# Linear attention with experts: denominators summed by block-diagonal ones and inverted on VectorE channel by channel

## The edit

The weights and the moving operand of the sums change places: 128x128 block-diagonal ones are the weights and `qz` moves, so each denominator comes out once for each channel of its head, channels on partitions, 512 columns a pair. VectorE clamps them out of PSUM into `den_all` and inverts them in place, 256 columns a tile, at the end of the tile's step. The widening, the transposes and the copy out of PSUM go. The scores of the next tile wait for the clamp.

```diff
--- before.py
+++ after.py
@@ -315,9 +315,7 @@
     krow = [sb(f"krow{n}", [P, 2, E]) for n in range(2)]
     A = [sb(f"A{n}", [P, 4, 4, P]) for n in range(2)]
     S = sb("S", [P, EC, P])
-    den, den_rec = sb("den", [P, 2, H]), sb("den_rec", [P, 2, H])
-    den_wide = sb("den_wide", [P, 2 * H, D])
-    den_all = [sb(f"den_all{n}", [P, 2, EC, P]) for n in range(2)]
+    den_all = [sb(f"den_all{n}", [P, EC, 2 * P]) for n in range(2)]
     o = [sb(f"o{n}", [P, EC, P]) for n in range(2)]
     o_hi = [sb(f"o_hi{n}", [P, EC, P], F32R) for n in range(2)]
     o_lo = [sb(f"o_lo{n}", [P, EC, P], F32R) for n in range(2)]
@@ -442,7 +440,7 @@
                 wait(pe, "q_spread", pairs(b, p))
                 wait(pe, "sc_masked", tiles(b, i - 1))
                 wait(pe, "sc_copied", tiles(b, i - 1))
-                wait(pe, "den_out", pairs(b, (i + 1) // 2 - 1))
+                wait(pe, "den_ok", pairs(b, (i + 1) // 2 - 1))
                 for c in range(EC):
                     for j in range(4):
                         r = slice(32 * j, 32 * j + 32)
@@ -464,19 +462,10 @@
             def denominators(b, p):
                 wait(pe, "qz_done", pairs(b, p))
                 wait(pe, "sc_masked", tiles(b, 2 * p))
-                for t in range(2):
-                    for c in range(EC):
-                        mm = pe.matmul(pS4[:, 0, t * H + c * HC:t * H + (c + 1) * HC], qz[p % 2][:, c, t * P:t * P + P], blocks[:, :, 0],
-                                       start=t == 0 and c == 0, stop=True, skip_group_check=True)
+                for c in range(EC):
+                    mm = pe.matmul(pS4[:, 0, c * 2 * P:(c + 1) * 2 * P], blocks[:, :, :].rearrange("p h v -> p (h v)"), qz[p % 2][:, c, :],
+                                   start=True, stop=True)
                 mm.then_inc(s["den_done"], 1)
-
-            def spread_denominators(b, p):
-                wait(pe, "den_widened", pairs(b, p))
-                for t in range(2):
-                    for c in range(EC):
-                        mm = pe.transpose(pS4[:, 0, (t * EC + c) * P:(t * EC + c) * P + P],
-                                          den_wide[:, t * H + c * HC:t * H + (c + 1) * HC, :].rearrange("p h d -> p (h d)"), ident[:, :])
-                mm.then_inc(s["den_spread"], 1)
 
             def sums(b, i):
                 p, t = (i % TB) // 2, i % 2
@@ -548,7 +537,6 @@
                         h2_transpose(b - 1, u, free)
                     if not last:
                         if i % 2 == 0:
-                            spread_denominators(b, p)
                             qk(b, p + 1, 0, "q_done", ("h32_done", pairs(b, p + 1)))
                         else:
                             v(b, p + 1)
@@ -652,11 +640,6 @@
                             elu_parts(b, p + 1, "k_done", ek, rk, ("k_done_el", pairs(b, p)), "k_parts")
                             norm(b, p + 2)
                             spread_q(b, p + 1, tiles(b, i - 2))
-                        else:
-                            wait(act, "den_inv", pairs(b, p))
-                            wait(act, "den_spread", pairs(b, p - 1))
-                            act.activation(den_wide[:, :, :], den_rec[:, :, :].rearrange("p t (h o) -> p (t h) o", o=1).broadcast_to([P, 2 * H, D]),
-                                           ACT.Copy).then_inc(s["den_widened"], 1)
                     if not behind(1):
                         lead_o(b, i - 1)
                     if 4 <= i and not first:
@@ -667,9 +650,6 @@
                         norm2(b - 1, i - 3)
                     if not last:
                         if i % 2 == 0:
-                            wait(act, "den_spread", pairs(b, p))
-                            wait(act, "o_done", tiles(b, 2 * p - 3))
-                            act.activation(den_all[p % 2][:, :, :, :].rearrange("p t c l -> p (t c l)"), pS4[:, 0, :], ACT.Copy).then_inc(s["den_out"], 1)
                             elu_parts(b, p + 1, "q_done", eq, rq, ("q_el", pairs(b, p)), "q_parts")
                         else:
                             v_rows(b, p + 1, i)
@@ -800,10 +780,12 @@
 
             def invert(b, p):
                 wait(dve, "den_done", pairs(b, p))
-                dve.tensor_scalar(den[:, :, :], pS4[:, 0, 0:2 * H].rearrange("p (t h) -> p t h", t=2), DEN_MIN, None, ALU.max).then_inc(s["den_ok"], 1)
-                wait(dve, "den_ok", pairs(b, p))
-                wait(dve, "den_widened", pairs(b, p - 1))
-                dve.reciprocal(den_rec[:, :, :], den[:, :, :]).then_inc(s["den_inv"], 1)
+                dve.tensor_scalar(den_all[p % 2][:, :, :], pS4[:, 0, :].rearrange("p (c l) -> p c l", c=EC), DEN_MIN, None, ALU.max).then_inc(s["den_ok"], 1)
+
+            def reciprocals(b, i):
+                part = den_all[i // 2 % 2][:, :, i % 2 * P:(i % 2 + 1) * P]
+                wait(dve, "den_ok", pairs(b, i // 2))
+                dve.reciprocal(part, part).then_inc(s["den_inv"], 1)
 
             def body(b, first, last):
                 for i in range(2 if last else TB):
@@ -816,7 +798,6 @@
                                           causal[:, :].rearrange("p (o l) -> p o l", o=1).broadcast_to([P, 4, P]), ALU.mult).then_inc(s["sc_masked"], 1)
                         if i % 2 == 0:
                             split(b, p + 1)
-                            invert(b, p)
                     if i == 2 and not first:
                         wait(dve, "mv2", tiles(b - 1, TB - 1))
                         dve.tensor_copy(mean2_kept[:, :, :], mean2[:, :, :]).then_inc(s["mean2_kept"], 1)
@@ -839,17 +820,21 @@
                     if not behind(1):
                         j = i - 1
                         wait(dve, "num_done", tiles(b, j))
-                        wait(dve, "den_out", pairs(b, j // 2))
+                        wait(dve, "den_inv", tiles(b, j))
                         wait(dve, "ohi", tiles(b, j - 2))
-                        dve.tensor_tensor(o[j % 2][:, :, :], pN[:, 0, :, :], den_all[j // 2 % 2][:, j % 2, :, :], ALU.mult).then_inc(s["o_done"], 1)
+                        dve.tensor_tensor(o[j % 2][:, :, :], pN[:, 0, :, :], den_all[j // 2 % 2][:, :, j % 2 * P:(j % 2 + 1) * P], ALU.mult).then_inc(s["o_done"], 1)
                         wait(dve, "st_done", tiles(b, j))
                         dve.tensor_tensor(S[:, :, :], pSt[:, 0:EC * P].rearrange("p (c n) -> p c n", c=EC),
                                           blocks[:, :, :].rearrange("p (o h) v -> p o (h v)", o=1).broadcast_to([P, EC, P]), ALU.mult).then_inc(s["state_out"], 1)
                         if i % 2 == 0 or last:
                             rest_o(b, j)
+                    if i % 2 == 0 and not last:
+                        invert(b, p)
+                        reciprocals(b, i)
                     if i % 2 and not last:
                         sum_k(b, p + 1)
                         rest_o(b, j)
+                        reciprocals(b, i)
                     if i == 2 and not first:
                         wait(dve, "mean2_kept", b)
                         wait(dve, "xn2_done", pairs(b - 2, PB - 1, 2))
```

## What the kernel has to compute

```python
# q, k = elu(.) + 1 per head; chunks of the sequence carry S and Z
attn = einsum('bhld,bhmd->bhlm', qi, ki) * causal
num  = einsum('bhlm,bhme->bhle', attn, vi) + einsum('bhld,bhde->bhle', qi, S)
den  = attn.sum(-1) + einsum('bhld,bhd->bhl', qi, Z)
S, Z = S + einsum('bhmd,bhme->bhde', ki, vi), Z + ki.sum(axis=2)
...
out  = num / maximum(den, 1e-6)[..., None]     # then @ W_out.T
```

## The kernel as it stood

| what | value |
|---|---|
| median of 3 runs | 1450.98 us (1450.01 to 1450.99) |
| the profiled execution's own time | 1449.86 us |
| its span in the trace | 1448.3 us |
| PE / PEld / DVE / ACT / POOL busy | 1310.5 / 1106.8 / 702.2 / 721.1 / 721.6 us |
| first and last clamped denominators | start at 47.6 and 596.6 us |
| `den_wide` (ACT) | 0.63 us, 32 times |
| `den_all` (ACT, out of PSUM) | 0.59 us, 32 times |

### One profiled run, no edit

How to read it: one execution, slowest core, us unless ns; L and a number is a source line. 1 busy time by engine, 2 the same in 40 slices (tenths; PEclk the granted TensorE clock), 3 DMA queues, 4 the chain that set the end, 5 groups by cost and what they waited for, 6 DMA issues and landing times. The chain is left out here.

```text
span 1448.3 us, 31682 instructions
## 1 busy us (share of the span) xinstructions
PE 1310.5 (90%) x10043; PEld 1106.8 (76%) x10044; DVE 702.2 (48%) x1504; ACT 721.1 (50%) x1290; POOL 721.6 (50%) x570
## 2 busy tenths in 40 slices
PE   4798989999999999959799699999999999969997
PEld 2686878888888887848587588888888877858886
DVE  3577776666676666645365422222122212216666
ACT  2575767777777777654355233333333333313332
POOL 1222635363636353551468486657565854225664
PEclk8899999999999999969999899999999999989999
DMA  6700110211102020052354553555453544223443
GB/s 212 248 2 2 33 64 24 73 36 58 64 30 90 4 94 0 29 138 73 106 166 160 202 167 132 179 172 179 151 174 130 188 137 167 73 88 104 146 144 116
DMA packets 97055, 157.69 MB, mean 109 GB/s; under 512 B 7512, under 2 KB 75096, under 8 KB 96864
## 3 DMA queue, kind: packets, MB, share of 16 engines
q1 hardware_dynamic: 61584, 98.91, 20.6%
q0 software_dynamic: 11008, 33.57, 7.2%
q10 hardware_dynamic: 24400, 24.39, 5.3%
HBM read 103.85 MB, written 52.99 MB: 108 GB/s over the span
## 5 line engine op out<-in xcount | busy, mean ns | idle before, releaser
L1849 POOL TENSOR_TENSOR w_hi<-raw,nought 128x1024 fp32r<-128x1024 f32 x62 | 117.3, 1892 | 153.4 <-DMA raw<-in_rw 142.4
L711 POOL TENSOR_SCALAR_AFFINE_SELECT A<-A 128x1536 f32<-128x1536 f32 x64 | 102.7, 1604 | 146.8 <-ACT A L643 146.7
L1989 DVE TENSOR_TENSOR r_prod<-r_U,r_act_g 128x512 f32<-128x512 f32 x84 | 58.1, 692 | 233.9 <-ACT r_act_g L1947 233.9
L1904 PE MATMUL r_D<-w_down,LG 128*128 x672 | 159.1, 380 | 1.5 <-ACT LG L1961 1.5
L1947 ACT ACTIVATE r_act_g<-r_G 128x512 f32<-128x512 f32 x84 | 50.2, 597 | 213.6 <-PE r_U L91 213.6
L1851 POOL TENSOR_TENSOR w_lo<-raw,w_hi 128x1024 fp32r<-128x1024 f32 x62 | 147.5, 2379 | 4.9
L1904 PEld LDWEIGHTS r_D<-w_down,LG 128*128 128x128 f32 x672 | 121.1, 190 | 15.1 <-issue 2.1
L1284 POOL DMA_INDIRECT slot_rows<-f_sw_raw,slot_i x64 | 69.1, 1080 | 67.9 <-DVE slot_i L1397 35.2
L691 POOL TENSOR_TENSOR qz<-qT,k_sums 128x512 f32<-128x512 f32 x33 | 43.2, 1310 | 106.4 <-DVE k_sums L772 106.4
L1983 DVE TENSOR_TENSOR x_lo<-r_X,x_hi 128x256 fp32r<-128x256 f32 x84 | 35.6, 425 | 121.9 <-ACT x_hi L1938 121.9
L643 ACT ACTIVATE A<-pS 128x1536 f32<-128x1536 f32 x64 | 92.2, 1440 | 0.0
(11 more groups left out here) (277 smaller groups left out, 3843.9 us busy)
## 6 DMA issues: line engine op xcount, KB each, us to landing
raw<-in_rw SPq DMA_DIRECT2D x64, 512.0 KB, 5.4
w_down<-in_rw SPq DMA_DIRECT2D x32, 512.0 KB, 3.8
slot_rows<-X SPq DMA_DIRECT2D x24, 512.0 KB, 6.3
r_rows<-slot_rows ACTq DMA_DIRECT2D x44, 256.0 KB, 2.9
slot_results<-LG ACTq DMA_DIRECT2D x42, 256.0 KB, 2.9
X<-in_x SPq DMA_DIRECT2D x8, 1024.0 KB, 12.2
f_sw_raw<-h_rows POOLq DMA_DIRECT2D x16, 512.0 KB, 4.5
out<-s_res SPq DMA_DIRECT2D x16, 512.0 KB, 3.2
```

The source lines that it names most:

```text
L711: pool.affine_select(out=a, in_=a, compare_op=ALU.is_ge, fill=0.0, base=0, pattern=[[0, 12], [1, P]], channel_multiplier=-1).then_inc(s["s ...
L1849: pool.tensor_tensor(w_hi[:, slot, w], raw[k][:, w], nought[:, :].broadcast_to([P, W3]), ALU.add).then_inc(w_lead, 1)
L1904: mm = pe.matmul(pD[:, 0:E], aT[k % 2][:, j, :], w_down[:, bass.ds(slot, 1), j * E:(j + 1) * E].rearrange("p a w -> p (a w)"), start=j == ...
```

## Expected

TensorE, 94% busy, was taken to bound the attention stage at 17.65 us a pair; VectorE would become the bound, adding 6 us over some 23 pairs and 18 us over nine: +24 us, 1475 us, range 1446 to 1500 us.

## On the chip

The kernel now needs 5.0% more time.

| | before | after |
|---|---|---|
| median (us) | 1450.99, 4 runs, 1450.01 to 1451.66 | 1523.43, 4 runs, 1519.37 to 1530.05 |
| profiled execution (us) | 1449.86, span 1448.3 | 1521.03, span 1519.4 |
| ratio after to before | | 1.0498, 95% interval 1.0478 to 1.0519 |
| first to last clamp of denominators, start (us) | 47.6 to 596.6 = 549.0 | 47.4 to 673.5 = 626.1 |

The kernel is 72 us slower, and the stretch that counts is the one from the first to the last clamp: 77.1 us more over the 31 intervals between pairs. The stages behind the attention give some 5 us back.

The account below looks back on a forecast made before the run.

Parts of the forecast that it names:

- VectorE becomes the bound, +24 us: Attention stage: VectorE at about 17.9 us a pair overtakes TensorE, adding 6 us over some 23 pairs and 18 over nine.
- VectorE's waits: Attention stage: self-waits and waits for ScalarE and TensorE add at least 1.5 us a pair to VectorE's 16.2 us.
- The inversion at 2.15 us: VectorE, attention stage: one inversion of 256 columns takes about 2.15 us, at 8 ns a column and about 0.1 us fixed.
- TensorE down to 16.8 us a pair: Attention stage: without transposes and their wait, and with new matmuls of 0.7 to 1.4 us, TensorE could fall to about 16.8 us.
- The other side: Attention stage: VectorE hides 1.7 us inversions in its waits, TensorE's 0.9 us a pair returns, 1425 to 1440 us; faster: 0.20.

## Review

### Why the prediction was wrong

**The cause.** From the first to the last clamp of denominators, which is the stage of attention, the changed kernel takes 77.1 us more than the kernel before, and two further kernels divide them. Inversions of 256 columns cost 44.0 us (584.2 us with them, 540.2 with 32 columns a tile inverted and the other 224 left as they are, both free of instruction reloads). Reloading TensorE's loop costs 41.9 us (626.1 us, against 584.2 with the loop shifted by 128 instructions). All the rest of the change saves 8.8 us (540.2 against 549.0). So the slowdown has two main causes of about one size, the inversions on VectorE and the loop's new place in TensorE's program. Each figure compares one profiled execution with another and holds to a few microseconds: from the ninth clamp on, where all five returns to the loop's head lie, the reloads cost 45.1 us (467.9 against 422.8), while in the eight intervals ahead of it, where there is no return, the shifted kernel took 3.2 us longer.

**The step that failed: nothing in the sum stood for the program's place.** The prediction named TensorE as what bounds the stage before the change (94% busy), rightly, and summed operations and waits to +24 us, 1475 us, at most 1500. It held no term for fetching instructions, which put that cost at nothing; it was 41.9 us. The change removed 128 instructions ahead of TensorE's loop over batches, whose start moved from 76 to 204 instructions into a packet of 256; at each of five returns to its head nine packets were then fetched again and TensorE stood still for 7.8 us. That is shown both ways: 128 idle increments ahead of the changed kernel's loop take the instruction packets from 82 to 37 and the stage from 626.1 to 584.2 us; the same increments in the kernel before take them from 38 to 83 and the stage from 549.0 to 595.2 us. This step alone put the time out of the range: without the reloads it would be about 1483.5 us, an estimate (1495.0 measured with the increments, less the 11.5 us by which they delay the start).

The Trainium skill, "Runtime: NRT & Kernel Launch", section "Instruction fetch mechanics", says that instructions are refilled in 16 KiB blocks of 256, that TensorE's memory holds 2048, and that a taken branch to a target outside a two-page window forces a fetch before execution goes on. The packets here agree (0.62 MB in 38), and so does a pause at the branch back. A window of two pages does not agree: in the kernel before, the loop of 1,624 instructions lies in seven packets, and its five returns fetched none again (38 packets in all). The loop has 1,560 instructions after and 1,624 before, fewer than 2048 both times; it is held in one place and fetched anew in the other, the shorter one too. Which rule draws the line is open: the two loops that were held begin 76 instructions into a packet and the two that were fetched anew 204, but their ends moved as well (164 and 100 instructions into a packet against 228 and 36).

**VectorE becomes the bound, +24 us: right in direction, too small in the steady batches.** The prediction put 18 us on nine pairs of the first two batches, which hold eight and where VectorE also takes moments, and 6 us on the rest. With the loop shifted, the first eight intervals between pairs take 161.4 us against 147.2 before, +14.2, and the other 23 take 422.8 against 401.8, +21.0. The term that was mis-sized is VectorE's waits. For a steady pair the prediction set 16.2 us of VectorE's work and at least 1.5 us of waits against 17.65 us; it wrote 17.9 us for their sum, which is 17.7, so the 6 us came from 0.2 us a pair that no row gives. With the loop shifted a steady pair takes 18.4 us (422.8 / 23), and VectorE is busy 82% from 210 to 510 us: 15.0 us of work and 3.3 us of waits. So VectorE is not full, yet TensorE waits, as the inversion stands in VectorE's order ahead of short operations that TensorE needs. In the changed kernel:

```profile
318.48 0.40 DVE L779 TENSOR_TENSOR o_lo<-o,o_hi 128x256 fp32r<-128x256 f32 x1
...
318.80 1.75 DVE L788 RECIPROCAL den_all<-den_all 128x256 f32<-128x256 f32 x1
...
320.46 0.63 DVE L797 TENSOR_TENSOR A<-pS,causal 128x512 f32<-128x512 f32 x1
...
321.14 1.22 PE L466 MATMUL pS<-qz,blocks 128*128 128x256 f32 x2 [1.02 <-DVE A L797]
```

The mask of the scores starts when the inversion ends, and TensorE's sums wait 1.02 us for it. With the loop shifted, TensorE's waits on VectorE's mask, clamp and keys from 210 to 510 us are:

```profile
PE pS L468 <- DVE A L799: 12.2, 9, 3.3
PE pS L449 <- DVE den_all L785: 8.8, 7, 1.4
PE pS L449 <- DVE kT L736: 6.5, 4, 1.6
```

27.5 us over 16 pairs, 1.7 us a pair, which is more than the whole loss of 0.9 us a pair (21.0 / 23). The cost of the inversions can also be seen without the rest of the change: two of them a pair, added to the kernel before, lengthen its stage by 45.4 us.

**The inversion at 2.15 us: too dear.** It takes 1.75 us. With 0.353 us for 32 columns this is 6.2 ns a column and about 0.15 us fixed; the prediction took 0.1 us fixed and 8 ns a column. The size erred toward slower, so it hid part of the shortfall: two inversions are 3.5 us a pair, not 4.3, and still cost more than was summed.

**TensorE down to 16.8 us a pair: over-valued.** With inversions of 32 columns a pair takes 540.2 / 31 = 17.4 us, against 17.7 before. The 0.9 us of transposes and their wait went, but the scores now wait 0.5 us a pair for the clamp, and the new sums cost 1.06 us (19.0 us over 18 pairs with 32 columns inverted) where 0.98 went. The prediction read 1.04 for the latter: the 144 records of the sums in its window are 18 pairs, not 17. In the changed kernel itself the new sums cost 19.1 us over 15 pairs, 1.27 us, at a mean granted clock of 0.93 to 0.95.

**The other side, VectorE hiding the inversions for 1425 to 1440 us: refuted.** Its condition, an inversion of about 1.7 us, came true, but VectorE hid only half of them: 64 inversions longer by 1.40 us each are 89.6 us of work, of which 44.0 us, half, came through.

### What to carry to other kernels

An engine's idle share is not free room for a long operation, as half of the inversions' added work came through here: look at what stands behind it in the engine's order, and who waits for that. Where a loop's body or the code ahead of it grows or shrinks, compare the instruction packets of the two traces and look for "issue" waits at the loop's head before blaming the work that was changed; moving the loop by harmless instructions ahead of it is a cheap test, if their own time (10 to 12 us for 128 here) is taken off.

### What was not expected of the hardware

- TensorE's loop of 1,560 instructions was fetched anew at every return, nine packets and 7.8 us each, and held when it began 128 instructions later; the kernel before does the same the other way round, with pauses of 6.1 to 6.6 us. Why these are shorter is not shown.
- Each pause has a sequel: after 7.8 us without work the granted clock was 0.50 for 280 to 284 us, and the first sixteen score records took 2.09 us where 1.15 is usual. In the kernel before with its loop moved by 128 instructions, about 15 us of the 46.2 are beyond the pauses.
- 128 semaphore increments on TensorE at the start of the program, where it first waits 11 us for ScalarE, delayed the stage by 10 to 12 us. They run from 1.1 to 20.5 us, 0.15 us each, so the wait hid only about half of them.
